# Attention maxima written straight into a query operand, and the PSUM banks of units and scores split three to two

## The diff under test

Three things are altered.

- The maxima's unit banks go from two to three, and the banks of the heads' scores from three to two.
- The maxima are brought into rows 96 to 127 of PSUM by a plain float32 product with the identity, in place of a transpose into rows 0 to 31. ScalarE copies them into rows 96 to 127 of the first group's query operand itself, and one DMA copies these rows from there to the other three groups. MT is gone.
- Every group's operand now holds all 32 rows of maxima, so the scores contract over 128 rows in place of 104, and the mask that pads the keys has one set of columns per group, which keeps for each head its own two rows.

```diff
-        SA, SB, PU, PM = 0, 2, 5, 6
+        SA, SB, PU, PM = 0, 3, 5, 6
+        NSA, NSB = 3, 2
...
-                    for g in range(G):
-                        sp.dma_start(QK[KA:KB, ph, 0, g, :].bitcast(F32), MT[8 * g:8 * g + 8, :].bitcast(F32)).then_inc(sh_ok[g], 16)
+                    sp.dma_start(QK[KA:P, ph, 0, 1:G, :].bitcast(F32),
+                                 QK[KA:P, ph, 0, 0:1, :].bitcast(F32).broadcast_to([P - KA, G - 1, S])).then_inc(sh_ok, 16)
...
-                                   mask(0).broadcast_to([P, S]), op=ALU.mult)
+                                   mask(g, 0).broadcast_to([P, S]), op=ALU.mult)
...
-                    if not isinstance(i, int) or i >= 1:
-                        for g in range(G):
-                            act.wait_ge(sh_ok[g], 16 * i)
-                    act.activation(MT[:, :], ps[0:32, PM, 0:S], ACT.Copy).then_inc(mts_ok, 1)
+                    act.activation(QK[KA:P, ph, 0, 0, :], ps[KA:P, PM, 0:S], ACT.Copy).then_inc(mts_ok, 1)
...
-                                   ps[:, SB + (pb + h) % 3, :].rearrange("p (a t) -> p a t", a=TT),
+                                   ps[:, SB + h % NSB, :].rearrange("p (a t) -> p a t", a=TT),
...
-                                      ps[:, SA + u % 2, :].rearrange("p (h k) -> p h k", h=2),
+                                      ps[:, SA + ((ph + 1) % NBUF + u) % NSA, :].rearrange("p (h k) -> p h k", h=2),
...
-                    if dyn or n >= 2:
-                        pe.wait_ge(mx_ok, n - 1)
+                    if dyn or n >= NSA:
+                        pe.wait_ge(mx_ok, n - NSA + 1)
...
-                    mm(ps[:, SA + u % 2, :], QK[0:KA, pa, 0, g, qt * P:(qt + 1) * P],
+                    mm(ps[:, SA + (pa + u) % NSA, :], QK[0:KA, pa, 0, g, qt * P:(qt + 1) * P],
...
-                    if h % J == 0:
-                        pe.wait_ge(sh_ok[h // J], (b + 1) * 16)
-                    if dyn or n >= 3:
-                        pe.wait_ge(ex_ok, n - 2)
+                    if h == 0:
+                        pe.wait_ge(mts_ok, b + 1)
+                    elif h == J:
+                        pe.wait_ge(sh_ok, (b + 1) * 16)
+                    if dyn or n >= NSB:
+                        pe.wait_ge(ex_ok, n - NSB + 1)
...
-                        last = mm(ps[:, SB + (pb + h) % 3, kt * S:(kt + 1) * S],
-                                  KZ[0:KB, pb, g, j, kt * P:(kt + 1) * P], QK[0:KB, pb, 0, g, :],
+                        last = mm(ps[:, SB + h % NSB, kt * S:(kt + 1) * S],
+                                  KZ[:, pb, g, j, kt * P:(kt + 1) * P], QK[:, pb, 0, g, :],
...
-                        last = pe.transpose(ps[0:32, PM, a * P:(a + 1) * P],
-                                            MHL[:, a, :, :, :].rearrange("p g l j -> p (g l j)").bitcast(F32), ident)
+                        last = mm(ps[KA:P, PM, a * P:(a + 1) * P],
+                                  MHL[:, a, :, :, :].rearrange("p g l j -> p (g l j)").bitcast(F32), ident,
+                                  start=True, stop=True)
```

More of the change, by code:

```diff
@@ L44 @@
 KA = 96
-KB = 104
 NBUF = 3
@@ L53 @@
 C_MASK = C_IDENT + P
-C_BEFORE = C_MASK + J
+C_BEFORE = C_MASK + G * J
 C_ONES = C_BEFORE + P
@@ L97, in layer_kernel @@
         MHL = sb("MHL", [P, TT, G, 2, J], F32R)
-        MT = sb("MT", [32, S], F32R)
         PR = sb("PR", [P, 8, TT, S])
@@ L183, in layer_kernel @@
         mts_ok = sem("mts_ok")
-        sh_ok = [sem(f"sh_ok{g}") for g in range(G)]
+        sh_ok = sem("sh_ok")
         sb_ok = sem("sb_ok")
@@ L223, in layer_kernel, with mask @@
         ident = cst[:, C_IDENT:C_IDENT + P]
-        def mask(j):
-            return cst[:, C_MASK + j:C_MASK + j + 1]
+        def mask(g, j):
+            return cst[:, C_MASK + g * J + j:C_MASK + g * J + j + 1]
         before = cst[:, C_BEFORE:C_BEFORE + P]
@@ L436, in pad_keys @@
                 pool.tensor_tensor(KZ[:, pf, g, 0, :], QK[:, pf, 1, g, :].bitcast(F32),
-                                   mask(0).broadcast_to([P, S]), op=ALU.mult)
+                                   mask(g, 0).broadcast_to([P, S]), op=ALU.mult)
                 for j in range(1, J):
                     last = pool.tensor_scalar(KZ[:, pf, g, j, :], QK[:, pf, 1, g, :].bitcast(F32),
-                                              mask(j), 1.0, ALU.mult, ALU.mult)
+                                              mask(g, j), 1.0, ALU.mult, ALU.mult)
                 last.then_inc(kz_ok, 1)
@@ L1436, in constants @@
         c[p, C_IDENT + p] = 1.0
[L1437 to L1440, removed]
+        for g in range(G):
+            if p < KA:
+                c[p, C_MASK + g * J + p % 32 // DH] = 1.0
+            elif (p - KA) // (2 * J) == g:
+                c[p, C_MASK + g * J + p % J] = 1.0
         c[p, C_BEFORE + p + 1:C_BEFORE + P] = 1.0
```

## What the kernel has to compute

```python
def _L0_attn_ref(x, Wq, bq, Wk, bk, Wv, bv, Wo, bo):
    ...
    q = apply_rope(q, rope)
    k = apply_rope(k, rope)
    scores = jnp.einsum('bhqd,bhkd->bhqk', q, k) / math.sqrt(Dh)
    attn = jax.nn.softmax(scores, axis=-1)
    out = jnp.einsum('bhqk,bhkd->bhqd', attn, v)
    out = out.transpose(0, 2, 1, 3).reshape(B, S, d)
    return out @ Wo + bo
...
x = x + _L0_attn_ref(_layernorm(x, axis=-1), ...)
x = x + _L0_ffn_ref(_layernorm(x, axis=-1), ...)
```

## Baseline

| what | before |
|---|---|
| time, median of 3 runs (lowest to highest) | 524.31 us (522.38 to 524.96) |
| time of the profiled execution | 525.02 us |
| span in the profile | 523.2 us |
| TensorE busy over the span | 478.3 us (91%) |
| VectorE, ScalarE, GpSimd busy | 72%, 57%, 67% |
| stretch 60 to 290 us (steady attention): TensorE, VectorE, ScalarE, GpSimd busy | 224.14, 185.72, 166.71, 172.39 us of 230 |
| granted TensorE clock in that stretch | 1.00 |

### Its profile

How to read it: one execution, slowest core, us unless ns; L and a number is a source line. 1 busy time by engine, 2 the same in 40 slices (tenths; PEclk the granted TensorE clock), 3 DMA queues, 4 the chain that set the end, 5 groups by cost and what they waited for, 6 DMA issues and landing times. The chain is left out here.

```text
span 523.2 us, 12524 instructions
## 1 busy us (share of the span) xinstructions
PE 478.3 (91%) x3679; PEld 371.1 (71%) x3679; DVE 375.2 (72%) x919; ACT 298.0 (57%) x738; POOL 350.0 (67%) x581
## 2 busy tenths in 40 slices
PE   3589999999999999989999699588999999999994
PEld 2336777776677677766777466346999999999663
DVE  5388688878878878877888878426766568767446
ACT  2115668767767776876787458432555555555310
POOL 5695887778587867857766504777777277157671
PEclk9659999999999999999999889969999999999998
DMA  5431154313222312524321100113444355344532
GB/s 153 113 89 46 37 165 138 87 51 92 54 59 77 90 36 60 184 75 133 88 61 39 30 0 24 43 45 102 124 135 130 110 145 146 96 142 123 151 91 76
DMA packets 55144, 47.62 MB, mean 91 GB/s; under 512 B 7600, under 2 KB 49712, under 8 KB 55088
## 3 DMA queue, kind: packets, MB, share of 16 engines
q1 hardware_dynamic: 50992, 38.53, 26.5%
q0 software_dynamic: 4096, 8.40, 5.4%
HBM read 16.35 MB, written 17.43 MB: 65 GB/s over the span
## 5 line engine op out<-in xcount | busy, mean ns | idle before, releaser
L834 DVE TENSOR_REDUCE MX<-ps 128x2 f32<-128x512 f32 x256 | 169.6, 687 | 51.3 <-PE ps L1117 48.4
L544 ACT ACTIVATE PR<-ps 128x512 f32<-128x512 f32 x256 | 146.8, 597 | 71.1 <-PE ps L1134 69.8
L1117 PE MATMUL ps<-KZ,QK 96*128 96x512 f32 x256 | 119.9, 475 | 12.6 <-DVE MX L834 7.5
L1134 PE MATMUL ps<-QK,KZ 104*128 104x256 f32 x512 | 114.6, 308 | 4.1 <-DMA QK<-MT 2.5
L1134 PEld LDWEIGHTS ps<-QK,KZ 104*128 104x128 f32 x512 | 89.9, 191 | 36.7 <-issue 17.3
L1380 PE MATMUL ps<-tok,VX 128*128 128x128 f32 x680 | 90.1, 276 | 2.1 <-DVE VX L1027 1.9
L408 POOL DMA_INDIRECT PR<-ys,SLOT x64 | 63.0, 984 | 42.6 <-DMA ys<-late 22.5
L439 POOL TENSOR_SCALAR KZ<-QK,cst 128x256 fp32r<-128x256 f32 x192 | 88.6, 477 | 0.0
L1380 PEld LDWEIGHTS ps<-tok,VX 128*128 128x128 f32 x680 | 82.6, 192 | 2.9 <-DVE VX L1027 2.8
L391 POOL DMA_INDIRECT xs<-XN,SLOT x64 | 62.8, 981 | 19.6 <-issue 19.6
L1117 PEld LDWEIGHTS ps<-KZ,QK 96*128 96x128 f32 x256 | 51.0, 200 | 30.2 <-DVE MX L834 13.4
(11 more groups left out here) (125 smaller groups left out, 632.0 us busy)
## 6 DMA issues: line engine op xcount, KB each, us to landing
QK<-HL SPq DMA_DIRECT2D x192, 64.0 KB, 2.0
HL<-xs SPq DMA_DIRECT2D x27, 192.0 KB
ys<-late SPq DMA_DIRECT2D x27, 192.0 KB
xs<-XF SPq DMA_DIRECT2D x8, 512.0 KB, 3.7
up_raw<-in_w_up SPq DMA_DIRECT2D x9, 256.0 KB, 2.8
out<-X SPq DMA_DIRECT2D x8, 256.0 KB, 2.7
xs<-XF SPq DMA_DIRECT2D x3, 448.0 KB, 3.4
dn_raw<-in_w_down SPq DMA_DIRECT2D x9, 128.0 KB, 2.6
```

What stands on the lines that cost most here:

```text
L544: act.activation(PR[:, h % 8, :, :], ps[:, SB + (pb + h) % 3, :].rearrange("p (a t) -> p a t", a=TT), ACT.Exp, scale=SCALE).then_inc(ex_ok, 1)
L834: dve.tensor_reduce(MX[:, qt, 2 * hp:2 * hp + 2], ps[:, SA + u % 2, :].rearrange("p (h k) -> p h k", h=2), op=ALU.max, axis=AX.X).then_inc ...
L1117: mm(ps[:, SA + u % 2, :], QK[0:KA, pa, 0, g, qt * P:(qt + 1) * P], KZ[0:KA, pa, g, j:j + 2, :], start=True, stop=True).then_inc(sa_ok, 1)
L1134: last = mm(ps[:, SB + (pb + h) % 3, kt * S:(kt + 1) * S], KZ[0:KB, pb, g, j, kt * P:(kt + 1) * P], QK[0:KB, pb, 0, g, :], start=True, sto ...
```

## Measured

Run time went up by 0.97%.

| what | before | after |
|---|---|---|
| time, median of 15 runs (lowest to highest) | 524.47 us (522.05 to 528.38) | 529.69 us (525.96 to 532.18) |
| ratio to before, with 95% interval | | 1.0097 (1.0074 to 1.0120) |
| span in the profile | 523.2 us | 527.8 us |
| TensorE busy, 60 to 290 us | 224.14 us | 220.57 us |

The account below looks back on a forecast made before the run. TensorE was taken to bound the steady attention. 0.5 us times 16 iterations, +8 us, less 2 us of waits removed, gave +6 us: 529.5 us predicted, between 523.5 and 535.5 us.

Parts of the forecast that it names:

- The score hole: Head of slot 9 waits for the exponential of slot 7 with two score banks: about 0.7 us in every iteration.
- The slack: TensorE's later waits on ScalarE, 0.19 us (slot 13) and 0.26 us (output projection), absorb part; some 0.3 us remains.
- the premise that TensorE bounds the whole steady attention: TensorE busy 224.14 of 230 us; nearly every hole added to its order lengthens the iteration of 18.57 us.
- The product of the maxima: Four float32 matmuls replace two transposes: 0.61 us against 0.38, so 0.2 us more in each iteration.
- The waits removed: Waits on the maxima's DMAs (1.9 us) and VectorE-held units (4.6 us) shrink; 2 us credited in the sum.
- The 128 contraction rows: In the score matmuls, contracting over 128 rows was taken as free, as the columns stay the same.
- The strongest way to the other side: Score hole falls wholly into existing waits; 6.5 us of waits vanish, less 3 us for maxima: near 521 us; faster 0.14.

## Afterwards

### Why the prediction was right on the time, and where a step missed

The main cause of the loss of 1.0% (1.0097, 1.0074 to 1.0120) is shown in two parts of about equal size. With only the banks changed, so that two instead of three hold scores, the kernel before becomes 0.5% slower (1.0051, 1.0025 to 1.0078), and with only the float32 product in place of the transposes of the maxima also 0.5% (1.0053, 1.0031 to 1.0076). With the banks put back to two for units and three for scores, the changed kernel is only 0.3% slower than before (1.0031, 1.0007 to 1.0054). The forecast was 529.5 us; the measured median is 529.69.

Each iteration of the attention has 16 slots, each with one unit (a matmul for the row maxima) and one head (the scores that ScalarE exponentiates). Six iterations in the middle (85 to 197 us), in which GpSimd copies the normalized tokens, and five late ones behind them, which have no copies, turn out to be different.

- **The score hole.** The prediction said that with two banks the head of slot 9 waits about 0.7 us for the exponential of slot 7. In the middle it is there in two pieces, 0.30 us at the head of slot 8 and 0.45 us at that of slot 9; late only the second piece is there, 0.44 us. All waits of heads on exponentials from 60 to 290 us grow from 1.5 to 8.8 us. The Trainium skill, Perfetto Trace Analysis, section Optimization Strategy, says: "Consistent bubbles — the same gap repeating for a stretch of the kernel on the engine that should be saturated — can mean there isn't enough SBUF/PSUM for the next tile to be allocated". This case agrees: the gap of 0.45 us repeats on the busiest engine with two score banks, and with three the whole wait is 1.2 us.
- **The slack: the step that missed.** The prediction let two later waits of TensorE on ScalarE (0.19 and 0.26 us) take up part of the hole and left 0.3 us in each of 16 iterations. No iteration of the steady attention is like that. With the banks alone changed, the middle iterations lose nothing (18.59 us against 18.60), and the late ones lose 0.63 us (18.32 against 17.69). The two waits were read from the middle, where ScalarE is itself held some 0.7 us in front of its second norm by two GpSimd copies; in the late iterations of the kernel before neither that hold nor the two waits exist, so there is no slack. With the copies moved ahead these two waits are gone from the kernel before, and its middle iterations fall from 18.60 to 17.77 us, while the changed kernel stays at 18.73: the wait had hidden the hole. So the premise that TensorE bounds the whole steady attention also failed: in the middle iterations of the kernel before, the wait for the copies set the length.
- **Luck in the total.** The slack step put 16 times 0.3 us, about 5 us, on the score hole. Six iterations at nothing and five at 0.63 us come to 3.2 us. In the times the banks alone cost 2.7 us with the gain of the third unit bank in it; with that gain of some 1.4 us added back it is about 4 us, an estimate from these two runs. The product, put at 3.2 us, measured 2.8. So the total was right because too much in the middle iterations and too little in the late ones nearly balance, not because its terms were right.
- **The product of the maxima.** Put at 0.2 us an iteration; it measured 0.20 us on the spot, and 0.17 to 0.20 us in the length of the iterations with the product alone changed. Nothing took it up. That TensorE's own order is the limit in that stretch is a reading of the trace, which marks no idle time there, and was not tested.
- **The waits removed.** Put at 2 us net of 6.5. In the profile the wait on the DMA of the maxima cost more than its row of 1.9 us said: the kernel before has two late iterations of 19.61 and 18.23 us where its others take 17.6 to 17.7, some 2.5 us, and in the four profiles with the direct write no head waits for a DMA. In the times the direct write shows less: with it, three score banks and the product the ratio is 1.0031, with the product alone 1.0053, and the intervals overlap. The third unit bank gave back little, as forecast: taking it away lengthens the attention by 1.4 us (272.18 to 273.60 us), 0.06 to 0.09 us per iteration.
- **The 128 contraction rows.** Taken as free; the score matmuls have a mean of 308 ns in both the kernel before and the changed kernel with three score banks.
- **The strongest way to the other side**, all of the hole falling into waits that exist, is what happens in the middle iterations and only there. It would have needed the late ones too.

### What to carry to other kernels

Before the slack of one iteration is multiplied by the number of iterations, compare the lengths of the iterations along the trace: here two kinds (18.6 and 17.7 us) ran the same units and heads. With two score banks, waits of 0.75 us in an iteration cost nothing in the one kind, and a wait of 0.45 us cost 0.6 us in the other. A hole that costs nothing can be hidden by another wait, and removing that wait alone then brings little: moving the two copies made the kernel 0.9% faster with three score banks, and shortened a middle iteration by 0.01 us with two. Count what the consumer of a bank does between two of its evictions, too: in this kernel moving one bank from the scores, whose consumer ScalarE does two other evictions between two exponentials around slot 7, to the units, whose waits are short and frequent, cost 0.5%.

### What was not expected of the hardware

A 32-column product and the 32-column matmuls behind it run into one another: in the trace the four matmuls of the maxima start between 164.79 and 165.14 us, and the first ones of the product with the values start at 164.80. Four matmuls in place of two transposes cost 0.20 us on the spot (1.75 us against 1.55 from the head in front of them to the unit behind). Reading them off from the value projection's four matmuls, which took 0.61 us where the two transposes took 0.38, had suggested 0.23.
